# Banded attention stage of a fused transformer kernel: which engine's queue issues the output stores and the refills of V

**Trace summary.** One profiled execution on the slowest core, in us unless ns is written; L12 is line 12 of the kernel. 1 busy time (PEld: TensorE's weight loads), 2 busy tenths in 40 slices (PEclk: granted clock), 3 DMA queues, 4 the chain that ended last, 5 costly groups with the idle time before them and its releaser, 6 DMA issues. The chain is left out here.

```text
span 2812.7 us, 61429 instructions
## 1 busy us (share of the span) xinstructions
PE 2601.8 (93%) x22788; PEld 1367.5 (49%) x22788; DVE 2110.8 (75%) x6645; ACT 1746.5 (62%) x2377; POOL 719.0 (26%) x1201
## 2 busy tenths in 40 slices
PE   6966889869998799999999999999999999999688
PEld 5854667658997233333333333333333333333278
DVE  5545889846664688888888888888888888888056
ACT  5943556535665166766766766766766766766433
POOL 3633555545553210110110110110110110110143
PEclk9987999989999599999999999999999999999899
DMA  7778878667754922012022102111101102000384
GB/s 234 259 227 210 235 208 220 192 154 221 228 177 152 217 55 54 18 38 55 27 60 55 38 19 55 52 35 55 51 5 55 51 5 55 6 5 10 90 255 140
DMA packets 207914, 300.84 MB, mean 107 GB/s; under 512 B 26844, under 2 KB 161280, under 8 KB 207584
## 3 DMA queue, kind: packets, MB, share of 16 engines
q1 hardware_dynamic: 205408, 292.92, 36.5%
q10 hardware_dynamic: 2208, 4.00, 0.6%
HBM read 192.76 MB, written 104.09 MB: 106 GB/s over the span
## 5 line engine op out<-in xcount | busy, mean ns | idle before, releaser
L980 ACT ACTIVATE causal_probs<-causal_s_bank 128x1024 f32<-128x1024 f32 (+3 forms) x1280 | 1087.0, 893 | 458.3 <-PE causal_s_bank L889 311.1
L1043 DVE TENSOR_REDUCE causal_part<-causal_m_bank 128x1 f32<-128x512 f32 x1536 | 977.1, 684 | 128.7 <-PE causal_m_bank L942 121.7
L942 PE MATMUL causal_m_bank<-causal_KA,causal_QA 96*128 96x512 bf16 (+3 forms) x2560 | 776.9, 356 | 25.8 <-DMA causal_KA<-k_parts 18.3
L889 PE MATMUL causal_s_bank<-causal_QA,causal_KA 108*128 108x512 bf16 (+3 forms) x2560 | 706.0, 348 | 2.2 <-ACT causal_probs L980 1.7
L919 PE MATMUL causal_o_bank<-causal_probs,causal_V 128*17 128x512 f32 (+3 forms) x5120 | 591.8, 534 | 0.4 <-ACT causal_probs L980 0.4
L1039 DVE CUSTOM_DVE_ANT_0 causal_junk<-causal_m_bank,causal_mask_q 128x128 bf16<-128x128 f32 (+3 forms) x1024 | 446.3, 486 | 111.7 <-PE causal_m_bank L942 106.0
L942 PEld LDWEIGHTS causal_m_bank<-causal_KA,causal_QA 96*128 96x128 bf16 x2560 | 204.4, 97 | 645.9 <-DVE causal_part L1043 308.3
L1030 DVE CUSTOM_DVE_ANT_0 window_junk<-window_m_bank,window_mask_q 128x192 bf16<-128x192 f32 x1024 | 303.6, 353 | 75.0 <-PE window_m_bank L938 58.0
L889 PEld LDWEIGHTS causal_s_bank<-causal_QA,causal_KA 108*128 108x128 bf16 x2560 | 242.1, 98 | 193.2 <-ACT causal_probs L980 24.0
L1086 POOL TENSOR_SCALAR causal_neg<-causal_top 128x16 f32<-128x16 f32 x64 | 17.1, 267 | 1233.0 <-DVE causal_top L1050 1233.0
L893 PE MATMUL causal_s_bank<-causal_mask_k,ident_b 128*128 128x128 bf16 x1024 | 203.8, 220 | 0.0
(11 more groups left out here) (154 smaller groups left out, 3055.6 us busy)
## 6 DMA issues: line engine op xcount, KB each, us to landing
window_QA<-q_parts SPq DMA_DIRECT2D x90, 256.0 KB, 5.2
window_KA<-k_parts SPq DMA_DIRECT2D x90, 256.0 KB, 5.2
causal_QA<-q_parts SPq DMA_DIRECT2D x90, 256.0 KB, 4.9
causal_KA<-k_parts SPq DMA_DIRECT2D x90, 256.0 KB, 5.0
window_V<-values SPq DMA_DIRECT2D x32, 544.0 KB, 8.9
q_parts<-first_parts SPq DMA_DIRECT2D x32, 384.0 KB, 2.9
k_parts<-first_parts SPq DMA_DIRECT2D x32, 384.0 KB, 2.8
q_parts<-middle_parts SPq DMA_DIRECT2D x32, 384.0 KB, 2.8
```

Source lines behind the costliest of these rows:

```text
L889: last = pe.matmul(bank[:, off:GW], KA[0:ROWS + TOPS, buf, j, PAD + kb * P:PAD + (kb + 1) * P], QA[0:ROWS + TOPS, buf, j, PAD + g * GW + o ...
L942: last = pe.matmul(bank[:, h * n:(h + 1) * n], q_tile(t, j + h), KA[0:ROWS, buf, j + h, PAD + c * GW:PAD + c * GW + n], start=True, stop=True)
L980: act.activation(probs[:, n_pv % 2, 2 * half:2 * half + 2, off:GW], s_bank[:, n_half % 2, :, off:GW], ACT.Exp, scale=score_scale).then_inc ...
L1043: ins = dve.tensor_reduce(part[:, j, t, c:c + 1], bank[:, 0:n], AX, ALU.max)
```

**Old kernel.**

| what | us |
| --- | --- |
| median of three runs | 2814.36 |
| the profiled execution's own time | 2814.5 |
| its span | 2812.7 |
| busy over the span: PE, DVE, ACT | 2601.8, 2110.8, 1746.5 |
| busy in 330 to 420 us (90 us of the banded stage): PE, DVE, ACT | 80.33, 78.45, 52.13 |
| busy in 510 to 590 us (80 us): PE, DVE, ACT | 66.29, 58.40, 47.21 |

**Reference program.**

```python
x = x + attn_a(layernorm(x))      # banded: the stage that the change touches
x = x + ffn(layernorm(x))
x = x + attn_b(layernorm(x))      # causal
x = x + ffn(layernorm(x))

def attn_a(x):                    # per batch and head
    scores = q_block @ k_window.T * scale
    scores = where(abs(key - query) <= 32 and key in range, scores, -inf)
    return softmax(scores) @ v_window @ w_proj + b_proj
```

**Patch.** In the banded stage the four output stores, the store of sums and V's refills between batches move from SyncE's program to ScalarE's. There the stores stand behind the second copy to each half of `o_sb` and ahead of the copy of the turned maxima; the refills follow at the same place, two per slot in the slots that have them. SyncE keeps the loads of Q and K, V's first load, and the moves of sums and inverses. The causal stage's instructions stay as they are.

```diff
+        def store_half(queue, k, half):
+            cols = slice(half * 2 * GW, (half + 1) * 2 * GW)
+            for j in range(HG):
+                queue.dma_start(scr["out"][k * HG + j, :, cols],
+                                o_sb[32 * j:32 * j + D, half, :]).then_inc(out_done[half], 16)
+            queue.dma_start(scr["sums"][k * HG:(k + 1) * HG, cols],
+                            o_sb[D:P:32, half, :]).then_inc(out_done[half], 16)
 ...
 # SyncE
-                    for batch, g, done in next_values(n):
+                    for batch, g, done in () if windows else next_values(n):
                         if done:
                             sp.wait_ge(pv_done, done)
                         load_v(sp, batch, g)
 ...
-                        if g % 2:
+                        if g % 2 and not windows:
                             sp.wait_ge(o_copied, k * QG + g + 1)
-                            (four stores of o_sb, one of the sums)
+                            store_half(sp, k, g // 2)
 ...
 # ScalarE
                         act.activation(o_sb[:, n // 2 % 2, n % 2 * GW:(n % 2 + 1) * GW], o_bank[:],
                                        ACT.Copy).then_inc(o_copied, 1)
+                        if g % 2 and windows:
+                            act.wait_ge(o_copied, n + 1)
+                            store_half(act, k, g // 2)
+                    for batch, g, done in next_values(slot) if windows else ():
+                        act.wait_ge(pv_done, done)
+                        load_v(act, batch, g)
                     for k, g in turned_in(slot):
                         n = k * QG + g
                         act.wait_ge(top_turned, n + 1)
```

**After the run.** Run time went up by 1.9%.

The changed kernel takes 2861.84 us (median of four runs, 2859.92 to 2864.51) against 2811.04 us of the kernel before on the same chips: ratio 1.0189, 95% interval 1.0170 to 1.0209. It is slower by about 51 us, inside the predicted range of 2828 to 2875.

What follows compares the result with a forecast made beforehand. The prediction took the banded stage as a tight cycle of VectorE and TensorE, about 5.16 us a slot. Stores 32 plus refills 19 minus gains 11 gave +40 us, 2854; it predicted 2853 us, range 2828 to 2875.

Steps and rivals of the forecast that it cites:

- The slack of 1.7 us: Banded stage: ScalarE can spend about 1.7 us between the output copy and the copy of the turned maxima at no cost.
- ScalarE's issues are no faster than SyncE's: Issue times of the two queues: 630 ns on ScalarE against 595 on SyncE for the same transfer of K.
- The bank comes free 1.3 us late: Store slots: with issues typically costing 3.0 us, the turned maxima's bank frees 1.3 us late, TensorE waits and VectorE starves.
- catch up some 0.3: Store slots: VectorE regains some 0.3 us of the delay.
- 1.0 us a store slot, 32 us: Banded stage: a loss of about 1.0 us in each of 32 store slots, 32 us together.
- Refills, 19 us: V's refills at three batch boundaries: 15 us in six slots that also store, 4 us in six that don't.
- The gain from a relieved SyncE, 8 us: SyncE no longer waits for copies and V's last use, so loads are asked for earlier: 8 us gained, boundary stalls included.
- shorter issues, 3 us: Issues become shorter after the move: another 3 us gained.
- The other side: Issues on ScalarE barely exceed the slack, earlier loads remove boundary stalls: 2805 us; within 0.5% had 0.10, faster 0.04.

**Why the prediction was right, and which of its terms were off.**

**The main cause.** In the banded stage ScalarE's program has two copies in each slot of about 5.16 us: the output bank's, and behind it that of the turned maxima, which frees a bank of a three-deep ring that TensorE's maxima jobs need and hands work to GpSimd. The change puts 2.3 to 4.5 us of issues of stores and refills between the two, in every second slot. The profile shows the price in each of those slots: what the gap between the two copies exceeds 1.70 us by (a 2.39 us gap made a slot of 5.84 us, a 2.61 us gap one of 6.06 us), and 0.48 us more in the slot behind. Over 28 such slots that is 34.6 + 13.4 = 48.0 us; the stage grew by 48.8 us, with 4.8 us less in other stalls and 5.5 us more in its first and last slots. Holding ScalarE at that place for 2.56 us with two useless copies, no transfer moved, made the kernel slower by 34 us by the medians and 39 by the ratio (1.0139, 1.0095 to 1.0184) with the same waits; two of the four stores there, a gap of 1.12 us in the mean, cost nothing (1.0000, 0.9981 to 1.0019). So the cause is ScalarE's lateness at that place and not the queue of the transfers.

**The slack of 1.7 us**, worked out from the end of one copy and the start of the maxima job that needs the bank, was right for the bank. Its own rows give 377.40 - 0.59 - 375.04 = 1.77 us; the slots put the limit at 1.70: with the refills alone on ScalarE a gap of 1.69 us left the slot at 5.16 us, and with ScalarE held by two useless copies one of 2.61 us made it 0.90 us longer. It was wrong for the place as a whole, because GpSimd has less slack behind the same copy: with two of the four stores on ScalarE a gap of 1.38 us made the slot behind 0.15 us longer, and the one of 1.69 us was followed by a slot of 5.92 us, with a wait of TensorE for GpSimd in it.

**ScalarE's issues are no faster than SyncE's**: right. An output store took 442 ns at the median against 421 ns before; the store of sums 502 against 552. The prediction went by 12 loads of K on ScalarE's queue, issued up to 195.3 us, before the stage's first exponential near 220 (630 against 595 ns), which says less about the stage itself. Issue durations in ns (min/median/max), before and after:

```profile
L853 SPq DMA_DIRECT2D attn_out<-window_o_sb x128: 302/421/1509, 244.1 to 586.1; - x128
L738 ACTq DMA_DIRECT2D attn_out<-window_o_sb x128: 308/442/1537, 245.2 to 635.8; - x128
```

**"The bank comes free 1.3 us late" and the engines "catch up some 0.3": 1.0 us a store slot, 32 us.** The lateness was right (with the stores alone on ScalarE a mean of 2.87 - 1.70 = 1.17 us, in the full change, refills included, 2.94 - 1.70 = 1.24 us), the catching up failed. Instead of 0.3 us coming back, 0.48 us more was lost in the next slot, through GpSimd: its placing, 1.9 us long, started late, so it took up the next unit's maxima late, and TensorE waited for them in turn (22.2 us of waits, 1.4 before). The prediction followed the bank and left out the second reader of the same copy. With the stores alone on ScalarE the kernel was slower by 40 us by the medians and 43 by the ratio (1.0154, 1.0115 to 1.0192), not by 32.

**Refills, 19 us**: too large. 4 us were put on slots without stores, where two issues mostly took 0.9 to 1.4 us and fitted in (2.12 us at the longest, which cost the slot itself nothing); alone on ScalarE the refills cost a ratio of 1.0015 (0.9995 to 1.0036). The 15 us in slots with stores were priced by two issues of 2.45 us at a congested boundary; 1.0 to 1.2 us was usual, some 7 us in all. The full change lost about 10 us more than the stores alone, by ratios whose intervals overlap.

**The gain from a relieved SyncE, 8 us, and shorter issues, 3 us**: not shown. No variant was faster; with SyncE rid of two stores the ratio was 1.0000. The stage's excess beyond late slots and those behind them fell by 4.8 us in the changed kernel's profile (15.0 to 10.2), but it was 12.5 to 29.9 us in the five others with fewer issues on SyncE. The shorter issues had also been counted once already, in the 3.0 us taken for a group of stores that took SyncE 3.5. So that the time fell inside the range is in part luck: the stores were put too low by 8 to 11 us and the refills too high by about 9, which nearly cancels, and the 11 us of gain didn't come. +40 us was predicted, +51 measured.

**The other side**, a time of 2805 us because the issues would hardly exceed the slack: they exceeded it, by 1.24 us in the mean.

**Open.** Moving all the issues behind the copy of the turned maxima took away about 29 of the 53 us (1.0086, 1.0058 to 1.0113), and there the undisturbed slots lose nothing. The remainder, with the stores alone at that place 1.0108 (1.0079 to 1.0137), isn't explained. Its profile has six idle times of TensorE of over 1.2 us that nothing in it releases, where the kernel before and the changed one have two each; but the profile of the refills alone also has six, at a ratio of 1.0015. No run was made to find their cause.

The Trainium skill, in "Perfetto Trace Analysis", section "DMA Optimizations", says that balancing DMAs across the engines that can issue them may help if descriptor generation is the bottleneck. That condition wasn't met here: SyncE's queue waited 63.4 us in this stage for ScalarE's copies in the kernel before (total, times, longest), and no run gained.

```profile
SPq L853 <- ACT window_o_sb L990: 63.4, 20, 9.9
```

By the Trainium skill, "Perfetto Trace Analysis", section "DMA Instruction — HWDGE (DVE, Sync)", the issuing sequencer is free for its next instruction only when the descriptors have been generated. The trace agrees: in a store slot of the changed kernel ScalarE's copy starts at 407.95 us, 0.10 us after the last of five issues ends.

**What to carry to other kernels.**

Before moving DMA issues to an engine that looks idle, find what its next instruction releases and measure the slack at that very place: four tenths of ScalarE's time were free, but only 1.7 us of it between these two copies for the bank, and about 1.2 us for GpSimd. What stayed under both was free of charge; what went over the larger was paid in full. Follow every reader of the delayed result; a second one (GpSimd here) can turn one late copy into two late slots. Two extra copies in place of the stores separate the lateness of an engine from the effects of its queue in one run.

**What the runs showed of the hardware that was not expected.**

The time of an issue is not a constant of its kind: two refills of V took 0.96 us in one slot, 2.12 in another and 5.16 in a third, all on ScalarE's queue. While they last ScalarE starts no computation, though one that is already running goes on: with the refills alone on ScalarE an issue began at 319.61 us, inside a copy that ran from 319.55 to 320.15. TensorE has idle times of 1.3 to 3.7 us with no releaser in the profile, one within a run of 64 matmuls that have no wait between them. After two of them TensorE's granted clock was at its lower level, 1.2 instead of 2.4 GHz. The windows of the kernel with the stores alone on ScalarE, behind its copy of the turned maxima, one ahead of a stall of 2.93 us, one behind it, and one behind a stall of 3.67 us:

```profile
core 0: us, PE busy (x) PEld busy (x) DVE busy (x) ACT busy (x) POOL busy (x), PEclk, DMA share, GB/s
340.00:347.00 7.00, 6.07 (x143) 4.73 (x142) 5.91 (x41) 3.27 (x5) 4.08 (x7) 1.00 1.04 280
351.30:357.00 5.70, 5.27 (x79) 4.13 (x81) 2.40 (x16) 1.48 (x3) 1.78 (x1) 0.51 1.01 267
531.60:536.00 4.40, 4.37 (x55) 3.14 (x58) 1.94 (x13) 2.00 (x2) 0.00 (x0) 0.50 0.62 159
```

PEclk is 1.00 ahead and 0.51 and 0.50 behind, and VectorE's busy time falls from 5.91 of 7.00 us to 2.40 of 5.70: such a stall costs more than its own length. The pair of slots around the stall of 2.93 us was 5.3 us longer than two undisturbed ones, that around the stall of 3.67 us 6.6 us longer.
